# A new order of the preparation: quarter buffers, statistics by quarters, a later layer norm

### What does this kernel compute?

```python
def _L0_conv_ref(x, K_w, K_b, conv0_w, conv0_b, ln_w, ln_b, conv1_w, conv1_b):
    key = jnp.einsum('bchw,oc->bohw', x, K_w) + K_b[None, :, None, None]      # logits, 49 taps
    key = jax.nn.softmax(key.reshape(b, kk, hw).transpose(0, 2, 1), axis=1)   # over the pixels
    filters = jnp.einsum('bcn,bnk->bck', x.reshape(b, c, hw), key).reshape(b, c, k, k)   # gather
    filters = jnp.einsum('bcij,oc->boij', filters, conv0_w) + conv0_b[None, :, None, None]
    filters = relu(layernorm(filters) * ln_w + ln_b)
    filters = jnp.einsum('bcij,oc->boij', filters, conv1_w) + conv1_b[None, :, None, None]
    return depthwise_conv_7x7(x, filters)                      # an own filter per image and channel
def _L1_conv_ref(x, weights1, weights2):
    ...                             # fft2, a product by frequency over channels, ifft2
x = x + _L0_conv_ref(_gn(x), ...)   # x: 16 x 512 x 64 x 64, float32
x = x + _L1_conv_ref(_gn(x), ...)
```

### Which lines change?

`PERIOD` goes from 12 slots to 16 and `SPAN` from 19 to 26; layer norm, second dense product and bands of an image lie in the slots of the next image's logits. `xt` has five quarter buffers; the image with an odd number lies in buffers 1 to 4, the other in 0 to 3, and the buffer that is not shared is loaded a whole image ahead. Statistics go by quarters, the logits' scaled weights in four parts. ScalarE takes over `shift` for the first 14 steps, normalising, the two scalings of the filters and the first bias, and issues the pixel loads; GpSimd fills the bands. In a slot, pieces now stand before the copies ahead and before the convolution's matmuls. `XR` is 4 instead of 3, `BR` 3 instead of 6. The two images of the first forward transform are read back in slot 2 of the last image instead of slots 10 and 11. 24 convolution steps lie in the preparation.

```diff
-BR = 6
-XR, WR, ST = 3, 4, 3
+BR = 3
+XR, WR, ST = 4, 4, 3
...
-PERIOD, SPAN = 12, 19
+PERIOD, SPAN = 16, 26
-CONV_AT = (0, 1, 2, 4, 5, 10, 11)
+CONV_AT = (1, 11, 12, 13, 14, 15)
+LAST_CONV_AT = (16, 18, 20, 21, 23, 24, 25)
+SHIFT_FROM = START[-1] + 11
...
+ACT_SHIFTS = 2 + sum(n is not None for n in SLOT_STEP[:SHIFT_FROM])
+PE_AT = {0: ["mean"], 1: ["var"], 2: ["logits0"], 3: ["logits1"], 4: ["logits2"], 5: ["logits3", "rims", "logit_bias"],
+         7: ["peer_max", "eturn0", "eturn1"], 8: ["gather0", "eturn2"], 9: ["gather1", "eturn3"], 10: ["gather2"],
+         11: ["gather3", "total"], 12: ["taps"], 13: ["conv0"], 17: ["ln_mean"], 19: ["ln_var"], 22: ["conv1"],
+         25: ["bias_fold"]}
+DVE_AT = {0: ["stats2", "sum_means", "group_mean"], 1: ["group_var"], 2: ["means_by_tile"], 3: ["early_stats"],
+          5: ["logit_bias", "rims"], 6: ["logit_max"], 7: ["turn0", "peer_max"], 8: ["turn1"], 9: ["turn2"],
+          10: ["turn3", "weigh"], 11: ["total", "next_stats0"], 13: ["next_stats1"], 15: ["fil_stats"],
+          18: ["ln_mean"], 19: ["ln_var"], 20: ["ln_relu"], 26: ["bias_out"]}
+ACT_AT = {1: ["root"], 6: ["exp"], 7: ["eturn0", "eturn1"], 8: ["eturn2", "peer_exp", "image0"], 9: ["eturn3", "image1"],
+          10: ["image2"], 11: ["normalise", "early_image"], 12: ["taps"], 14: ["conv0"], 19: ["ln_root"], 22: ["conv1"]}
+POOL_AT = {23: ["band_fill"]}
+SP_AT = {2: ["spectral0", "spectral1"], 24: ["band_out"], 25: ["bands_in"], 26: ["spectral2"]}
...
+    def shift_by_act(self, act, n):
+
+        act.wait_ge(self.copied, n + 1)
+        self.nc.scalar.copy(self.xs[2 * QP:4 * QP, n % XR, :, 0:ERUN - 2], self.xs[0:2 * QP, n % XR, :, 2:ERUN]
+                            ).then_inc(self.shifted, 1)
...
             for s, n in enumerate(SLOT_STEP):
                 done = done if n is None else n
+                step(n, [(pieces[name], b) for b in reversed(range(IMGS)) for name in table.get(s - START[b], ())])
                 if ahead:
                     name, count, stage = ahead
                     last = next((i for i, k in enumerate(ORDER) if READY[STEPS[k][0]] > s), NSTEP) - 1
                     conv.upto(name, min(done + count, last), stage)
-                step(n, [(pieces[name], b) for b in range(IMGS) for name in table.get(s - START[b], ())])
...
+            def next_image(b, m):
+
+                act.wait_ge(pe_step["taps"], TURNS * b + CHUNK * (m + 1))
+                if b + 1 < IMGS:
+                    load_x(act, b + 1, 1 + m)
+                elif m < 2:
+                    spectral.load_weights(act, m)
+
+            def early_image(b):
+
+                if b + 2 < IMGS:
+                    act.wait_ge(pe_step["taps"], TURNS * (b + 1))
+                    load_x(act, b + 2, kept_slot(b))
...
+            def ahead(m):
+                conv.copy(act, m)
+                if m < ACT_SHIFTS:
+                    conv.shift_by_act(act, m)
...
+            def stats_of(b, slot):
+
+                dve.wait_ge(x_in[slot], 16 * x_loads(b, slot))
+                block = x[:, slot].rearrange("p i h c n -> p (i h) c n")
+                for c in range(CG):
+                    done(v.bn_stats(stats[:, slot, c].rearrange("p e t -> p (e t)"), block[:, :, c, :]))
```

More of the change, by code:

```diff
@@ L95, in order_steps @@
     order, slots, group = [], [], None
-    for s in range(READY[-1]):
-        free = s >= START[-1] + PERIOD or s % PERIOD in CONV_AT
+    for s in range(READY[-1] + 1):
+        free = s - START[-1] in LAST_CONV_AT if s >= START[-1] + PERIOD else s % PERIOD in CONV_AT
         if len(order) % GSTEPS == 0:
@@ L122 @@
[L122 to L131, removed]
@@ L138 @@
 TURNS = 16
+XSLOTS = NCH + 1
+CHUNK = TURNS // NCH
 COPY_AHEAD, SHIFT_AHEAD, EXPAND_AHEAD = 2, 2, 2
@@ L335, in __init__ @@
         self.wts, self.y_blk = wts, y_blk
-        self.weights = [shared[:, 0], shared[:, 1]]
-        self.img = shared[:, 2:2 + IMGS // 2].rearrange("p b (c w) -> p b c w", w=W)
+        self.weights = [shared[:, slot] for slot in (1, 2, 4, 0, 3)]
+        self.img = [shared[:, slot].rearrange("p (c w) -> p c w", w=W) for slot in (0, 3)]
         self.w_in = [sem(f"w_in{i}") for i in range(WRING)]
@@ L467, in prepare, with x_loads, load_x, schedule @@
         loads = ((group_avg, consts["group_avg"]), (kw, ap["kw_t"]), (kb2, ap["k_b"]), (ident, consts["ident"]),
[L468 to L471, removed]
-        NCONST, NDENSE = 16 * len(loads), 16 * len(dense_loads)
+                 (tile_mask, consts["tile_mask"]), (peer, consts["peer"]), (both, consts["both"]), (fold, consts["fold"]),
+                 (turn_mask, consts["turn_mask"]), (step_mask, consts["step_mask"]), (conv.edge_mask, consts["edge_mask"]),
+                 (conv.ch_mask, consts["ch_mask"]), (c1b, ap["c1_b"]))
+        dense_loads = ((c0w, ap["c0_t"]), (c0b, ap["c0_b"]), (all_avg, consts["all_avg"]), (lnw, ap["ln_w"]), (lnb, ap["ln_b"]),
+                       (c1w, ap["c1_t"]))
+        NCONST, NDENSE = 16 * len(loads), 16 * len(dense_loads)
+        def x_loads(b, slot):
+            return b + 1 if slot in range(1, XSLOTS - 1) else b // 2 + 1
+        def load_x(eng, b, slot):
+            first = b % 2
+            eng.dma_start(xt[:, slot], x_pix[b, slot - first]).then_inc(x_in[slot], 16)
         block = ctx.enter_context(nc.Block())
-        def schedule(ahead, step, pieces, table):
+        def schedule(step, pieces, table, ahead=None):
             done = -1
@@ L511, in next_bands, with in_last @@
                 conv.upto("bands", min(last, (done + 1) // GSTEPS + BR - 1), lambda g: conv.load_bands(sp, g))
-            def in_last(b, j, load):
+            def in_last(b, i):
                 if b == IMGS - 1:
-                    sp.wait_ge(pe_step["taps"], TURNS * b + TURNS // NCH * (j + 1))
-                    load()
-            known, done = [-1], [-1]
+                    if i // 2:
+                        sp.wait_ge(pe_step["taps"], TURNS * b + CHUNK * 3)
+                    else:
+                        sp.wait_ge(pe_step["taps"], TURNS * b)
+                    spectral.load_image(sp, conv, i)
             pieces = {"band_out": band_out, "bands_in": bands_in}
             for i in range(IMGS - 1):
[L522 to L526, removed]
+                pieces[f"spectral{i}"] = lambda b, i=i: in_last(b, i)
             def step(n, work):
@@ L535, in step @@
                 next_bands(done[0])
[L537 to L543, removed]
+            for slot in range(NCH):
+                load_x(sp, 0, slot)
+            sp.wait_ge(x_in[NCH - 1], 16)
+            load_x(sp, 1, kept_slot(1))
             sp.wait_ge(conv.xs_clear, 1)
             conv.upto("load", XR - 1, lambda m: conv.load(sp, m))
-            schedule(None, step, pieces, SP_AT)
+            schedule(step, pieces, SP_AT)
         @block.gpsimd
@@ L556, in ahead, with band_fill, step @@
                 conv.expand(pool, n)
-            schedule(("expand", EXPAND_AHEAD, ahead), lambda n, work: None, {}, {})
+            def band_fill(b):
+                pool.wait_ge(act_conv1, T * (b + 1))
+                nc.gpsimd.tensor_tensor(fshift[:], fsum[:], means[:, b % 2], ALU.mult).then_inc(p_fshift, 1)
+                centre = filw[:, :, TAPS // 2:TAPS // 2 + 1]
+                nc.gpsimd.tensor_scalar(centre, centre, 1.0, None, ALU.add).then_inc(p_centre, 1)
+                if b:
+                    pool.wait_ge(conv.band_stored, 16 * b)
+                else:
+                    pool.wait_ge(bandw_clear, 1)
+                pool.wait_ge(p_centre, b + 1)
+                rows = filw[:].rearrange("p (t c) (i j) -> p t j c i", c=PCH, j=K)
+                for t in range(TPAIRS):
+                    for o in range(JW):
+                        nc.gpsimd.tensor_copy(bandw[:, t, o:o + K, :, EROWS + 1:EROWS + 1 + K, o], rows[:, t]).then_inc(p_band, 1)
+                pool.wait_ge(p_fshift, b + 1)
+                if b:
+                    pool.wait_ge(pe_step["cbias"], b)
+                for q in range(QUADS):
+                    pair = fshift[:, PCH * (q % TPAIRS):PCH * (q % TPAIRS + 1)]
+                    nc.gpsimd.tensor_scalar(bias_sel[:, q], pair.unsqueeze(2).broadcast_to([P, PCH, JW * EROWS]),
+                                            turn_mask[:, q // TPAIRS:q // TPAIRS + 1], None, ALU.mult).then_inc(p_bias_sel, 1)
+            def step(n, work):
+                for piece, b in work:
+                    piece(b)
+            schedule(step, {"band_fill": band_fill}, POOL_AT, ("expand", EXPAND_AHEAD, ahead))
         @block.scalar
         def _(act):
+            for dst, src in loads:
+                act.dma_start(dst[:], src).then_inc(consts_in, 16)
             def take_root(b):
@@ new lines, in normalise, with taps @@
+            def normalise(b):
+                act.wait_ge(pe_step["taps"], TURNS * (b + 1))
+                act.wait_ge(s_rsum, b + 1)
```

(147 more changed lines are left out.)

213 lines of the change are left out of this document (63 added, 150 removed).

### Where does the old version spend its time?

The page is one execution under the profiler, slowest core; times in us unless marked ns, Lnnn a source line. Parts: engine busy times, 40 slices in busy tenths (PEclk is TensorE's granted clock), DMA queues, the critical chain, the costliest instruction groups (busy, mean ns, idle before and its releaser), DMA issues. The chain is left out here.

```text
span 1072.3 us, 20643 instructions; the slowest of 8 cores (1048.7 to 1072.3 us)
## 1 busy us (share of the span) xinstructions
PE 595.2 (56%) x9058; PEld 373.5 (35%) x9058; DVE 438.1 (41%) x710; ACT 279.1 (26%) x343; POOL 253.4 (24%) x390
## 2 busy tenths in 40 slices
PE   0186577556836688371174274654456545556654
PEld 0132443324314433240163162533334333434544
DVE  3547648674748538160421422222223223322224
ACT  0010004222313212251163263232233233223100
POOL 2000003222114311351242344222222344321000
PEclk9987568856875588756578586887678686787887
DMA  9607124711393118938657356987687768776767
GB/s 276 194 1 250 64 50 130 244 49 48 70 296 98 45 54 217 132 106 131 162 161 151 109 153 182 299 271 225 191 276 253 245 221 275 242 253 230 252 113 225
DMA packets 143129, 186.17 MB, mean 174 GB/s; under 512 B 106752, under 2 KB 124928, under 8 KB 133696
## 3 DMA queue, kind: packets, MB, share of 16 engines
q1 hardware_dynamic: 138432, 117.75, 41.9%
q10 hardware_dynamic: 4608, 67.11, 18.0%
HBM read 152.32 MB, written 32.51 MB: 172 GB/s over the span
## 5 line engine op out<-in xcount | busy, mean ns | idle before, releaser
L303 DVE COPY xs<-xs 64x2504 f32<-64x2504 f32 x64 | 107.9, 1689 | 297.5 <-ACT xs L284 297.0
L284 ACT COPY xs<-xs 32x2512 f32<-32x2512 f32 x64 | 146.0, 2285 | 220.2 <-POOL xs L260 219.4
L321 PE MATMUL conv_ps<-xs,ws 128*32 128x256 f32 x2048 | 161.3, 464 | 16.9 <-DMA ident<-in_ident 13.0
L252 POOL COPY xs<-rim 32x144 f32<-32x144 f32 x64 | 26.9, 420 | 511.8 <-DMA xs<-in_x_steps 511.8
L275 POOL TENSOR_TENSOR ws<-bands,ch_mask 128x256 f32<-128x256 f32 x128 | 95.3, 761 | 103.4 <-DMA bands<-band 103.4
L321 PEld LDWEIGHTS conv_ps<-xs,ws 128*32 128x32 f32 x2048 | 69.1, 129 | 93.6 <-issue 55.1
L617 DVE BATCH_NORM_STATS2 stats<-xt 128x6 f32<-128x512 f32 x128 | 77.3, 677 | 50.7 <-DMA xt<-in_x_pix 50.3
L1420 PE MATMUL m_ps<-xt,xr 128*32 128x64 f32 x3328 | 68.7, 252 | 22.9 <-issue 22.2
L1420 PEld LDWEIGHTS m_ps<-xt,xr 128*32 128x32 f32 x3328 | 64.0, 132 | 31.6 <-issue 29.4
L704 DVE STREAM_TRANSPOSE xt<-xt 128x1024 f32<-128x1024 f32 x64 | 73.0, 1206 | 0.1
L909 PE MATMUL z_ps<-xt,e_t 128*64 128x512 f32 x256 | 67.4, 667 | 5.9 <-DVE xt L704 4.6
(11 more groups left out here) (134 smaller groups left out, 689.3 us busy)
## 6 DMA issues: line engine op xcount, KB each, us to landing
xt<-in_wts ACTq DMA_DIRECT2D x22, 2048.0 KB, 9.4
xt<-in_x_pix SPq DMA_DIRECT2D x16, 2048.0 KB, 13.7
xs<-in_x_steps SPq DMA_DIRECT2D x64, 315.0 KB, 5.4
y_rest<-stage SPq DMA_DIRECT2D x48, 256.0 KB, 5.3
wk<-in_wts ACTq DMA_DIRECT2D x6, 2048.0 KB, 10.1
bands<-band SPq DMA_DIRECT2D x128, 64.0 KB, 3.6
xt<-in_wts SPq DMA_DIRECT2D x4, 2048.0 KB, 9.8
spec<-xh SPq DMA_DIRECT2D x2, 2112.0 KB, 9.3
```

The costliest lines, as they stand in the source:

```text
L284: self.nc.scalar.copy(self.xs[QP:2 * QP, n % XR, :, 0:ERUN - 1], self.xs[0:QP, n % XR, :, 1:ERUN]).then_inc(self.copied, 1)
L303: self.nc.vector.tensor_copy(self.xs[2 * QP:4 * QP, n % XR, :, 0:ERUN - 2], self.xs[0:2 * QP, n % XR, :, 2:ERUN]).then_inc(self.shifted, 1)
L321: ins = self.nc.tensor.matmul(self.ps[n % 2][QP * q:QP * (q + 1), part], lhs, rhs, start=s == 0, stop=s == 1)
```

### How fast was the old version?

| | before |
|---|---|
| time, median of 3 runs (lowest to highest) | 1073.66 us (1072.22 to 1078.91) |
| the profiled execution | 1074.06 us |
| its span on the slowest core | 1072.3 us |
| TensorE / VectorE / ScalarE / GpSimd busy | 595.2 / 438.1 / 279.1 / 253.4 us |
| TensorE busy from 130 to 237 us, with its granted clock | 72.23 of 107 us, 0.70 |
| VectorE, ScalarE, GpSimd busy in that stretch | 69.61, 23.82, 19.45 us |

### Did it help?

Change in run time: -11.6%.

The change takes 949.93 us (median of 4 runs, 948.73 to 953.54) against 1075.07 us before (median of 4, with one run more than in the table ahead of the change), a ratio of 0.884 with a 95% interval of 0.8801 to 0.8878. The profiled execution took 949.84 us, its span 948.0 us, with a mean granted TensorE clock of 0.780 on its slowest core (0.745 before).

A forecast was written before the change was run, and what follows sets the result against it. The prediction took one chain in each image's preparation, not one engine, to set the time. 84 us from three periods and about 30 from a forward-transform wait made about 114 us less: 960 us, range 920 to 1015.

The forecast's parts named there:

- the three reasons given: In each preparation period: layer norm after the next logits, one quarter image early, filter pieces and shifted copies off VectorE's queue.
- Three periods of the preparation: Logits of one image to the next's: period falls from 110 us to near 80, 3 x 28 = 84 us in all.
- Layer norm behind the next logits: On TensorE, the next image's logits no longer stand behind the older image's layer norm and second dense product: 17 us.
- A quarter of the next image loaded and counted early: In the preparation, the fifth buffer has a quarter's statistics done early: 5 to 10 us of VectorE and landing drop out.
- The shifted copies taken off VectorE: ScalarE makes both copies, about 2 x 2.3 us a step; 23 us for five steps, mostly hidden beside 33 us.
- About 30 of the 43.3 us: Forward transform: reading two images during the last logits frees about 30 us of TensorE's first wait for group statistics.
- The last image's tail: End of the preparation: the last image's tail has one convolution step more and stays as long.
- The strongest way to the other side: ScalarE delays evacuations and pixel loads; period grows 5 us, freed wait moves to fourth image: about 1088 us; slower, chance 0.04.

### Why was the prediction right, and where its reasons were not?

The forecast was 960 us within 920 to 1015, and the kernel takes 949.9 us. It added up 84 us from a shorter preparation and 30 us from an earlier reading of images. The preparation's periods did shrink for two of the three reasons given, the later layer norm and the early quarter. But the terms came out smaller than forecast, and a larger one that the forecast left out filled the gap: that the number was so close is luck.

- **The main cause was not in the forecast.** The largest single term is one number in the diff, four buffers for the convolution's blocks of pixels (`XR`) instead of three. The kernel before with the two ring sizes of the change alone (four block buffers, three buffers for bands instead of six) took 968.8 us, a ratio of 0.9085, where the whole change has 0.884; with the three band buffers alone it was 0.993. So the fourth block buffer brings about 90 us in the old order. The new kernel with three block buffers took 1002.3 us, ratio 0.9403, so that in the new order the fourth buffer still brings about 60 us. Without it, the change gives 0.060, about 64 us, where the forecast had 114. The two effects overlap: the new order is worth 0.053 with three block buffers (0.993 to 0.9403) and 0.025 with four (0.9085 to 0.884).
- **What the fourth buffer does.** Before, TensorE waited 86.6 us in the mixing for a small copy of VectorE that, for 85.2 of them, stood in VectorE's queue right behind the shifted copy of a late block: load, GpSimd, ScalarE and VectorE came one after the other, in one such case 11.3 us from the load's issue. With four block buffers instead of three in the old order (three band buffers in both) that wait fell from 90.6 to 20.7 us and the mixing from 357.0 to 304.7 us; in the new order the wait fell from 74.9 to 33.2 us and the mixing from 353.1 to 314.6. The forecast looked at the preparation and the first wait behind it only, and did not ask which wait of the later stages the larger ring would take away.
- **Three periods of the preparation, 28 us off each, 84 in all.** They gave 58.0, from 322.2 to 264.2 us, with 9.0 more ahead of the first, and with three block buffers they are as short (263.5 us): this is the new order's own gain. The first and third period did as forecast: they fell by 25.4 and 31.4 us. The second fell by 1.2, to 108.8: the mechanism was right and the term missed a new wait, 18.25 us in which TensorE stood in front of the first convolution step for its bands. Their 16 loads, of 64 KB in small packets, now run beside the next image's pixel loads and took 32.1 us to issue instead of 11.3. All five kernels with the new order show 28.9 to 32.1 us there and all three with the old order 11.3 to 12.2; that it is the pixel loads that slow them is read from these traces, and no run moved them apart.
- **Layer norm behind the next logits, forecast as 17 us a period.** Right in kind, the size about two thirds: with it put back ahead of the logits the kernel took 982.6 us and the periods grew by 13.1, 11.4 and 11.0 us.
- **A quarter of the next image loaded and counted early, forecast as 5 to 10 us a period.** Right on the mean of 7.7: with its statistics last, and for two periods its load too, the kernel took 965.1 us and the periods 7.4, 3.8 and 11.8 us more.
- **The shifted copies taken off VectorE, hidden on ScalarE.** Their cost was hidden, but they were no gain: with all second copies back on VectorE the kernel took 945.5 us, ratio 0.8861 against 0.884. VectorE then waits for ScalarE's first copies (46.3 us) instead of for its biased filters (54.3 us).
- **About 30 of the 43.3 us that TensorE waited ahead of the forward transform, since the image is read back just before.** The size was too large and the reason wrong. The wait fell to 28.5 us, by 14.8. With three band buffers in the old kernel, and the images read back where they were, it fell to 25.6 us: the stage ends when the SP queue has issued its band loads (27.5 us for 40 of them, 10.7 for 16), and VectorE starts 0.4 us after SP's last piece. Earlier reading of the images freed nothing that these traces show at this place. The stretch from these statistics to the mixing shrank by 18.1 us; in the old order the fourth block buffer alone takes it from 141.7 to 121.1 us, in the new order from 132.6 to 124.0.
- **The last image's tail has one step more and stays as long.** From the end of the last gather to the first forward statistics it is 111.8 us instead of 104.8, even with the shorter issue of bands; the old order with the new ring sizes has 88.0, so that the new order gives about 24 us back there. The forecast counted the steps wrong: one step more lies in the whole preparation, but behind the last gather there are twelve instead of nine. At about 3.6 us of TensorE for most steps there that would be about 11 us, an estimate; and TensorE stands 10.0 us for bands whose loads run beside loads of weights, as in the second period. No run isolated either: with the second copies on VectorE that stretch was still 108.9 us, and with the layer norm ahead of the logits 119.8.

The strongest way to the other side, that ScalarE, which goes through its work in order, holds up pixel loads and evacuations behind the convolution's copies, did not come about in sum: moving its 14 extra copies away changed nothing.

### What carries over to other kernels?

Before a new order is costed, price every constant of the diff by itself: a ring one buffer deeper acts in every stage that uses it, and here it outweighed the reordering that it came with (0.085 against 0.053 where each comes first, 0.056 against 0.025 where it comes second). Where an engine's wait names a tiny copy, look at what stands ahead of that copy in its engine's queue; the late item was a block of pixels that the convolution needed, and the copy belonged to the mixing. When a stage begins with all engines idle, look first at the last thing the slowest queue did in the stage before, not at the data that the stage reads. When a new order brings two pieces of work closer, look at which transfers they bring together.

### What did the runs show of the hardware?

Sixteen band loads (with the store ahead of them about 7,600 packets under 512 bytes, 1.7 MB) took 11.3 us to issue without pixel loads beside them (the kernel before) and 32.1 us beside three pixel loads of 2 MB each on another queue (the kernel after).

With one more block buffer (old order, three band buffers in both) the same three-engine chain of edits and copies ran the mixing 15% faster (357.0 to 304.7 us), while busy times hardly moved (TensorE 204.3 and 194.9 us, VectorE 96.1 and 93.5); the share of the DMA engines rose from 0.77 to 0.90 and the granted clock from 0.77 to 0.82. The Trainium skill ("Trainium Kernel Development and Optimization", section Best Practices) advises double buffers so that DMA overlaps compute. These runs agree with its aim and go further than its number: three buffers were too few here for a block that passes a load and three engines.

With the pixel loads issued from ScalarE instead of SP, a load of 2 MB landed a median 13.3 us after its issue (11 loads; 13.7 us for the 16 from SP before). The Trainium skill (the same page, section Key Constraints) says that DMAs from the different queues run on the same 16 DMA engines, so that another queue only saves time of issue. The two medians agree with it, but do not test it alone, since other transfers ran beside the loads in each kernel.
